# One post-norm transformer layer on eight cores: gate rows copied in a chain, some steps moved to other places and engines

**Profiler page.** The page is one execution under the profiler, slowest core; times in us unless marked ns, Lnnn a source line. Parts: engine busy times, 40 slices in busy tenths (PEclk is TensorE's granted clock), DMA queues, the critical chain, the costliest instruction groups (busy, mean ns, idle before and its releaser), DMA issues. The chain is left out here.

```text
span 136.7 us, 4809 instructions; the slowest of 8 cores (133.3 to 136.7 us)
## 1 busy us (share of the span) xinstructions
PE 121.1 (89%) x1971; PEld 89.4 (65%) x1972; DVE 101.7 (74%) x257; ACT 59.1 (43%) x130; POOL 87.4 (64%) x110
## 2 busy tenths in 40 slices
PE   6879989769999999998897899999999998999620
PEld 2434646546777677666786577869977886988420
DVE  6689988975999779985859824955748474869871
ACT  3463545344446554669522435166915131131101
POOL 8958598479795699896996700385365343785131
PEclk9999999999999999999999689999999999999996
DMA  4703636842211223211000032055552614335102
GB/s 108 211 8 59 131 72 151 98 87 62 63 21 46 62 62 67 64 23 42 5 5 5 3 98 62 23 89 122 86 104 44 158 44 109 113 124 111 43 0 77
DMA packets 12889, 9.79 MB, mean 72 GB/s; under 512 B 6578, under 2 KB 10420, under 8 KB 12868
## 3 DMA queue, kind: packets, MB, share of 16 engines
q1 hardware_dynamic: 12292, 9.22, 29.9%
q10 hardware_dynamic: 576, 0.26, 0.7%
HBM read 7.77 MB, written 0.56 MB: 61 GB/s over the span
## 5 line engine op out<-in xcount | busy, mean ns | idle before, releaser
L492 POOL TENSOR_TENSOR qbd_bf<-qbd_bf,gate_b 128x512 f32<-128x512 f32 x15 | 19.6, 1304 | 25.5 <-ACT qbd_bf L933 25.5
L452 POOL TENSOR_TENSOR maxmask<-rowmax,mask 128x512 bf16<-128x512 f32 x28 | 28.5, 1039 | 11.0 <-issue 6.2
L890 ACT ACTIVATE probs<-bank_b 128x512 f32<-128x512 f32 x32 | 17.5, 595 | 14.2 <-PE bank_b L544 14.2
L1047 DVE TENSOR_REDUCE rowmax<-bank_a 128x4 f32<-128x512 f32 x32 | 20.5, 681 | 0.9 <-PE bank_a L544 0.5
L933 ACT ACTIVATE qbd_bf<-gated 128x512 f32<-128x512 f32 x16 | 10.1, 631 | 23.2 <-DVE gated L1170 23.1
L544 PEld LDWEIGHTS bank_kv<-w_sb,qbd_bf 128*128 128x128 f32 x108 | 14.1, 191 | 5.5 <-DVE qbd_bf L1182 4.8
L544 PE MATMUL bank_b<-qbd_hl,kt_hi 32*128 32x256 f32 x128 | 16.4, 332 | 1.5 <-issue 1.1
L544 PE MATMUL bank_kv<-w_sb,qbd_bf 128*128 128x128 f32 x108 | 15.8, 282 | 1.9 <-DVE qbd_bf L1182 1.7
L544 PEld LDWEIGHTS bank_b<-qbd_hl,kt_hi 32*128 32x128 f32 x128 | 9.8, 187 | 6.4 <-issue 3.4
L1053 DVE RECIPROCAL rden<-bank_o 128x64 f32<-128x64 f32 x16 | 8.8, 551 | 4.5 <-PE bank_o L544 4.5
L544 PE MATMUL bank_b<-q_hl,w_hi 128*128 128x512 f32 x36 | 12.0, 415 | 0.0
(11 more groups left out here) (152 smaller groups left out, 287.2 us busy)
## 6 DMA issues: line engine op xcount, KB each, us to landing
gate_b<-gate_dram SPq DMA_DIRECT2D x16, 256.0 KB, 4.3
gate_b<-in_w SPq DMA_DIRECT2D x6, 192.0 KB, 3.1
qbd_hl<-q_hl SPq DMA_DIRECT2D x8, 112.0 KB, 2.3
w_sb<-in_w SPq DMA_DIRECT2D x3, 192.0 KB, 2.7
xt_sb<-in_x_t SPq DMA_DIRECT2D x2, 256.0 KB, 4.3
xn_sb<-in_x SPq DMA_DIRECT2D x2, 256.0 KB, 4.6
table<-in_consts SPq DMA_DIRECT2D x1, 386.0 KB, 5.3
out_y<-xn_sb SPq DMA_DIRECT2D x3, 128.0 KB, 1.8
```

The source lines that it names most:

```text
L452: pool.tensor_tensor(maxmask[:, i % 2, g], rowmax[:, i % 2, g].unsqueeze(2).to_broadcast([P, PAIRS, P]), mask_of(s, k).unsqueeze(1).to_bro ...
L492: pool.tensor_tensor(silu_g[:, n % 2, :], silu_g[:, n % 2, :], gate_of(n), ALU.mult).then_inc(scaled_ready, 1)
L890: act.activation(probs[:, i % 2, PER_BANK * g:PER_BANK * (g + 1)].rearrange("p h q -> p (h q)"), bank_b[g][:], ACT.Exp, scale=SCALE).then_ ...
L1047: dve.tensor_reduce(rowmax[:, i % 2, g], bank_a[g][:].rearrange("p (a j) -> p a j", a=PAIRS), AX_X, ALU.max).then_inc(max_ready, 1)
```

**Starting point.**

- time, median of 3 runs: 137.5 us (137.42 to 137.85)
- the profiled execution's own time: 138.45 us
- its span on the slowest core (core 4): 136.7 us; the eight cores 133.3 to 136.7 us
- TensorE matmul busy: 121.1 us, 89%
- VectorE busy: 101.7 us, 74%
- GpSimd busy: 87.4 us, 64%
- ScalarE busy: 59.1 us, 43%
- granted TensorE clock, mean: 0.979 on core 4; 0.979 to 0.994 on the eight

**Task.**

```python
x = _layernorm(x + attention(x))          # 16 heads, the 64 best keys at each position
scores = softmax(x @ gate_w.T)            # 8 experts
top_scores, sel = top_k(scores, 2)
routed = sum over the 2 chosen e of  (silu(g*x @ w1[e]) * (g*x @ w3[e])) @ w2[e]     # g: its score
shared = (silu(x @ w1s) * (x @ w3s)) @ w2s
out = _layernorm(x + shared + routed)     # (z - mean) / sqrt(var + 1e-5), over the channels
```

**Patch.**

- A gate row's copy is issued when the copy of the row before it has landed; before, from the third row on, when the gate of the row two ahead had been applied.
- The load of wo and the loads that come behind it (the expert weights, the late constants, gate_w, w2) are issued one turn later.
- On GpSimd the subtraction behind the gates' comparison moves from ahead of turn 14's maxima to behind turn 13's, and the lower part of x from turn 14 to turn 15.
- Unit 0's second norm moves from four VectorE instructions at steps 14 and 15 to four ScalarE instructions behind the silu of step 15. GpSimd computes the shift that they need (minus the mean, times the inverse deviation). Its output is stored by the count of these instructions.

```diff
-        W_IN_AT, W_HI_AT, W_LO_AT = 4, 7, 8
+        W_IN_AT, W_HI_AT, W_LO_AT = 5, 7, 8
...
             sp.dma_start(bo_sb[:], bo.to_broadcast([P, C])).then_inc(bo_in, 16)
+            sp.wait_ge(max_ready, HALVES * 4)
             sp.dma_start(wo_sb[:], wo_t).then_inc(wo_in, 16)
...
                 for e in range(EXPERTS):
-                    wait(sp, gated_ready, EXPERTS * u + e - 1 if e > 1 else 0)
+                    if e >= 1:
+                        sp.wait_ge(gate_in[u][e - 1], 16)
                     sp.dma_start(gate_b[u][:, e, :], gate_dram[u, e].partition_broadcast(P)).then_inc(gate_in[u][e], 16)
...
-                sp.wait_ge(y_ready, part + 1)
+                if u == 0:
+                    sp.wait_ge(y0_ready, tiles[-1] + 1)
+                else:
+                    sp.wait_ge(y_ready, part - 1)
                 store(sp, u, tiles)
...
+                elif u == 0:
+                    pool.wait_ge(x1_ready, UNITS)
+                    pool.tensor_scalar(less_mean[:], mv[:, 1, :, 0], -1.0, None, ALU.mult).then_inc(less2_ready, 1)
...
-                if i == 14:
-                    gates_compare(0)
                 if i < TURNS:
                     max_less_mask(i)
+                if i == 13:
+                    gates_compare(0)
...
-                if i == 14:
+                if i == 15:
                     lower_x(0)
...
                 if n == NE + 5:
                     inverse_deviation(0, 1, mv2_ready, 1, var2_done, rstd2_ready)
+                    pool.wait_ge(rstd2_ready, 1)
+                    pool.wait_ge(less2_ready, 1)
+                    pool.tensor_tensor(shift[:], less_mean[:], rstd[:, 1], ALU.mult).then_inc(shift20_ready, 1)
...
+                if n == NE + 6:
+                    act.wait_ge(shift20_ready, 1)
+                    act.wait_ge(z2_ready, 1)
+                    for t in range(UT):
+                        act.activation(y_sb[:, 0, t, :], z2[:, 0, t, :], ACT.Identity, bias=shift[:, t:t + 1],
+                                       scale=rstd[:, 1, t:t + 1]).then_inc(y0_ready, 1)
...
-                dve.wait_ge(x1_ready, UNITS)
+                dve.wait_ge(y0_ready, UT)
...
-                if n in (NE + 5, NE + 6):
-                    first = UT // 2 * (n - NE - 5)
-                    norm2(0, range(first, first + UT // 2), 1)
```

More of the change, by code:

```diff
@@ L265, in post_ln_layer @@
         shift2_ready, y_act_ready = sem("shift2_ready"), sem("y_act_ready")
+        less2_ready, shift20_ready, y0_ready = sem("less2_ready"), sem("shift20_ready"), sem("y0_ready")
         gate_step, lsub_ready, gate_ready = sem("gate_step"), sem("lsub_ready"), sem("gate_ready")
```

**Effect.** New time over old: 1.0484, so slower.

| | before | after |
|---|---|---|
| time, median | 137.68 us (4 runs) | 146.25 us (4 runs, 144.59 to 150.92) |
| ratio to before | 1 | 1.0484 (95% interval 1.0361 to 1.0607) |
| the profiled execution's own time | 138.45 us | 144.59 us |
| its span, slowest core | 136.7 us (core 4) | 142.1 us (core 2) |
| VectorE's waits for gate rows, slowest core | 6.6 us, 5 times | 21.1 us, 14 times |

The change makes the kernel 4.8% slower.

A forecast was written before the change was run, and what follows sets the result against it. The prediction took the experts' stage, with TensorE nearly always busy, to become held up by gate rows landing one after another: 137.5 + 4.2 (rows) - 0.7 (credit) = 141.0 us, range 136.8 to 143.8 us.

The forecast's parts named there:

- The cause: Experts' stage: a row asked for only when the one before has landed hides nothing; eight rows cost eight full landing times.
- The landing time of a lone row: Unit 1's gate rows: 3.3 us each, eight from 104.61 us end at 131.0 us, 4.2 us later than before.
- The prediction's way to a faster kernel: Gate-row copies with no neighbour land in 2.7 us, eighth at 126.2 us, unit 0's waits vanish: 136.4 us; chance faster 0.18.
- the step that failed: Unit 0's gate rows: a start about seven us ahead of first use, so only the last rows come later; nothing charged.
- The credit: Late in the experts' stage: VectorE loses two pairs of normalisations, and the gates' comparison moves on GpSimd; together 0.7 us gained.
- The sum: Whole kernel: 137.5 + 4.2 - 0.7 = 141.0 us.
- The weight loads a turn later: Later weight loads still land well ahead of their use; put at nothing.

**Why the prediction was right in its cause and too low in its size.**

The prediction said slower, 141.0 us with a range of 136.8 to 143.8 us. The kernel is slower by 4.8% (1.0361 to 1.0607), and the two runs after that this ratio rests on took 144.6 and 144.7 us, just beyond the range.

**The cause: right.** The main cause of the loss is that the gate rows' copies are chained, so that no copy's landing is hidden behind another's. The chain alone, put into the kernel before, gave a ratio of 1.0519; with the chain alone taken out of the changed kernel the ratio was 0.9802. And it is the missing overlap, not the issue by landing: with two copies under way in place of one the changed kernel took 135.4 us.

**The landing time of a lone row: right.** It was put at 3.3 us, eight in 26.4 us, which made the last use of a row 4.2 us later. Unit 1's eight took 26.9 us, 3.0 to 4.1 us each. One of the rows that the estimate rests on, of 3.7 us, was not quite alone: the next was issued 2.24 us behind it (86.97 and 89.21 us in the kernel before). The prediction's way to a faster kernel, copies that land in 2.7 us with no neighbour, did not come: the shortest of any core was 3.0 us.

The Trainium skill, page "DMA: Bandwidth & Descriptors", section "Anatomy of one DMA", fits copies issued from GpSimd by about 2.0 us of fixed time and the bytes at 436 GB/s, which would give an estimated 2.6 us for 256 KB. The copies here are issued from SyncE, and the trace's 3.0 us and more decide. The same page of the Trainium skill, section "Rules for kernel authors", says of overlapping a copy with compute to issue the copy early and wait for it late, so that the fixed setup cost overlaps. By that rule rows that are issued later, as in the chain, lose, and rows that are issued earlier, as with two under way, win; the runs agree: 1.0519 for the chain alone, 0.9743 with two.

**Unit 0: the step that failed.** The prediction said of unit 0 that its rows have a start of some seven us, so that only the last ones come later, and charged nothing. The rows say otherwise: in the profiled kernel unit 0's first row was issued 1.4 us sooner than before, yet unit 1's first row 0.5 us later, so 1.9 us were lost within unit 0. The start is used up after one row: VectorE waits for seven of unit 0's eight rows, as it does for seven of unit 1's. The chain of waits of the kernel after runs through six copies of unit 0, and from the gate of the sixth row through VectorE's work on unit 1's own gates to unit 1's first row:

```profile
77.81 3.87 DMA gate_b<-gate_dram
...
95.81 3.18 DMA gate_b<-gate_dram
...
99.02 0.69 DVE gated L1188
99.71 0.10 DVE lsum L1175
...
100.28 0.04 DVE gate L1178
...
102.75 0.60 ACT gate_rows L927
```

Before, the chain of waits passed that stretch almost wholly on TensorE, with no row in it:

```profile
77.09 1.86 PE bank_o L544 x64
...
99.40 0.71 PE bank_a L544 x3
```

With the chain in unit 1 alone, unit 1's first row was issued at 102.87 us in place of 105.07 us and the kernel took 143.59 us, a ratio of 1.0336. Its interval overlaps that of the whole change, so the 1.9 us are the trace's reading and not settled by the times.

**The credit: a gain, but not in front of the chain.** The prediction took 0.7 us off for the norm's move to ScalarE and the GpSimd steps. Without the chain these parts are worth more, 2.0% (0.9802). In front of the chain they bring no gain that the runs resolve: the ratio with them, 1.0484, and without them, 1.0519, have intervals that overlap almost wholly. At the end of the stage the lighter VectorE gains nothing, since it waits for rows in any case: from the last row's gate to the end 10.06 us, and 9.92 us before. Where the 2.0% arise was not tried part by part. The rows spread them: with the issue by use put back, unit 0's first row was issued 1.1 us sooner than before, unit 1's came 1.0 us less behind it, and unit 1's last gate another 1.1 us less behind that (means over cores 0 to 3 of one execution of each; the cores differ by more than this). For the first of the three the rows show a reason. Before, VectorE's comparison waited 1.02 us for GpSimd's subtraction; with the subtraction moved that wait is gone:

```profile
71.62 0.43 DVE L1147 TENSOR_TENSOR better<-ahead_by,table 128x256 f32<-128x256 f32 x1 [1.02 <-POOL ahead_by L487]
```

**The sum.** In the traces unit 0's first row comes 1.4 us sooner, unit 0 loses 1.9 us, and from unit 1's first row to the end it takes 37.0 us in place of 32.1 us: -1.4 + 1.9 + 4.9 = 5.4 us of span against the 3.5 us forecast (4.2 for the rows of unit 1, less 0.7 of credit). Unit 0's 1.9 us were missing, unit 1 was put 0.7 us too low, and the earlier start gave 0.7 us more than the credit. The profiled executions' own times differ by 6.1 us (138.45 to 144.59), so 0.7 us lie outside the slowest cores' spans; what they are stays open. By the runs the chain alone cost the kernel before 5.2%, some 7.2 us of 138.6 us, where the prediction had 4.2 us for it. And the 4.2 us were counted against unit 1 as it was before: against the changed kernel without a chain, which is 2.0% faster, unit 1's chain alone costs some 7.4 us (1.0336 less 0.9802, of 138.6 us). It takes back the gain of the rest in unit 1 as well, of which the rows show the 1.1 us above; the remainder is open. The weight loads a turn later cost nothing that shows: the kernel with them and without the chain is faster than before.

**What to carry to other kernels.**

Before making a transfer wait for another's landing, multiply the landing time of a lone copy by their number and compare it with the time in which the consumer uses them: here 8 x 3.3 = 26 us against 8 x 2.2 = 18 us (with two copies under way, a core that never waited for a row used one every 2.2 us, seven steps from 105.22 to 120.73 us). If that is too long, keep two under way; that each copy then takes longer (4.3 us against 3.2 us on the slowest cores) was no loss here, as more of them arrived in a given time. And a gain made ahead of a new bottleneck can disappear in it, as the 2.0% did here, so parts of a change that go together are measured apart.

**What the runs showed of the hardware.**

- With one under way, a 256 KB broadcast copy took 3.0 us at the least on every one of the eight cores, with medians of 3.0 to 3.2 us. In the row examined nothing moved for the first 0.75 us, and the 16 engines were then at most 0.53 busy (0.91 in the row behind it). With two under way the medians on the eight cores were 3.2 to 4.3 us.
- A late row need not lower TensorE's clock. On the slowest core of the kernel after, TensorE stood for 2.25 us ahead of 133.38 us waiting for VectorE, which had waited for the last row; then the granted clock of the last two fortieths is 0.5, TensorE's level of 1.2 GHz, and four products of the same form that took 0.61 us at 133.93 us took 1.06 us at 135.55 us:

```profile
133.93 0.61 PE L556 MATMUL bank_m<-w_sb,qbd_bf 128*128 128x128 f32 x4
...
135.55 1.06 PE L556 MATMUL bank_m<-w_sb,qbd_bf 128*128 128x128 f32 x4
```

On core 4 of the same execution TensorE stood longer, 2.75 us ahead of 133.11 us, and the same four products still took 0.61 us at 135.17 us; there, as on the other six cores, only the last fortieth of the tail falls. So the wait alone does not account for the fall on the slowest core, whose cause stays open.
